# Sums of squares as a high and a low part, summed over heads by two single-pass matmuls behind the next unit's scores

### What is the reference?

```python
def l2norm(t):
    return t / jnp.maximum(jnp.linalg.norm(t, axis=-1, keepdims=True), 1e-12)

def attn_layer(x, Wqkv, qs, ksc, Wo):
    b, n, _ = x.shape
    qkv = x @ Wqkv
    q, k, v = jnp.split(qkv, 3, -1)
    q, k, v = (sh(q), sh(k), sh(v))
    q = l2norm(q) * qs
    k = l2norm(k) * ksc
    q = q * cos * scale + rotate_half(q) * sin * scale
    k = k * cos * inv + rotate_half(k) * sin * inv
    out = local_attention(q, k, v)
    return out.transpose(0, 2, 1, 3).reshape(b, n, INNER) @ Wo

def ffn_layer(x, g, bln, W1, b1, W2, b2):
    xn = (x - mu) / jnp.sqrt(var + 1e-05) * g + bln
    a, gate = jnp.split(xn @ W1 + b1, 2, -1)
    return a * jax.nn.gelu(gate, approximate=False) @ W2 + b2

for i in range(DEPTH):
    x = attn_layer(shift_tokens(x), Wqkv[i], q_scale[i], k_scale[i], Wo[i]) + x
    x = ffn_layer(shift_tokens(x), ...) + x
```

### What was edited?

The sum of squares `sqs` is split in a high part in fp32r, copied by ScalarE between the turn copy and the copy of the attended heads, and a low part, the difference, subtracted by GpSimd between the normalisation of the probabilities and the two sums of the rotation. TensorE sums both over the heads with two fp32r matmuls that accumulate in the same bank, in place of one f32 matmul. These two are placed after the scores of the next unit, not at the end of their own. To make room in memory, the product of the feed-forward part is written over the Gelu's output (`gg`), and a buffer of the expert phase moves.

```diff
+        blocks_r = sbuf("blocks_r", 128, F32R)
+        sq_hi = sbuf("sq_hi", 2 * T, F32R)
+        sq_lo = sbuf("sq_lo", 2 * T, F32R)
-        hh = take(3 * T).rearrange("p (j t) -> p j t", j=3)
...
             def norms(i):
-                need(pe, p["sqadd"], i + 1)
+                need(pe, p["sq_lo_pool"], i + 1)
                 need(pe, p["scale_dve"], i)
-                pe.matmul(bank[2][:, :], blocks_s[:, :], sqs[:, i % 2, :], start=True, stop=True).then_inc(p["n2_mm"], 1)
+                pe.matmul(bank[2][:, :], blocks_r[:, :], sq_hi[:, i % 2 * T:i % 2 * T + T], start=True, stop=False)
+                pe.matmul(bank[2][:, :], blocks_r[:, :], sq_lo[:, i % 2 * T:i % 2 * T + T], start=False, stop=True) \
+                    .then_inc(p["n2_mm"], 1)
...
                 if 0 <= un < NU:
                     scores(un)
+                if 0 <= i - 1 < 2 * NG:
+                    norms(i - 1)
                 if 0 <= i < 2 * NG:
                     project(i)
...
                 if 0 <= un - 1 < NU:
                     attend(un - 1)
-                if 0 <= i < 2 * NG:
-                    norms(i)
                 if u == 5 and 0 <= n - 1 < ROWS:
                     gate(n - 1, 2)
...
+            def square_high(i):
+                need(act, p["sqadd"], i + 1)
+                need(act, p["n2_mm"], i - 1)
+                act.activation(sq_hi[:, i % 2 * T:i % 2 * T + T], sqs[:, i % 2, :], ACT.Copy).then_inc(p["sq_hi_act"], 1)
...
                 if 0 <= un - 1 < NU:
                     turned_out(un - 1)
+                if 0 <= i < 2 * NG:
+                    square_high(i)
+                if 0 <= un - 1 < NU:
                     heads_out(un - 1)
...
                 for j, (f0, fn) in enumerate(FT):
                     need(act, p["fg_mm"], 3 * m + j + 1)
-                    need(act, p["hh_dve"], 3 * m)
+                    need(act, p["fy_mm"], m)
                     act.activation(gg[0:fn, j, :], bank[(7, 3, 4)[j]][0:fn, :], ACT.Gelu,
...
             def square_sum(i):
                 need(pool, p["sq_act"], i + 1)
+                need(pool, p["sq_lo_pool"], i - 1)
+                pool.tensor_tensor(sqs[:, i % 2, :], sqb[:, i % 2, 0, :], sqb[:, i % 2, 1, :], ALU.add).then_inc(p["sqadd"], 1)
+
+            def square_low(i):
+                need(pool, p["sq_hi_act"], i + 1)
                 need(pool, p["n2_mm"], i - 1)
-                pool.tensor_tensor(sqs[:, i % 2, :], sqb[:, i % 2, 0, :], sqb[:, i % 2, 1, :], ALU.add).then_inc(p["sqadd"], 1)
+                at_ = slice(i % 2 * T, i % 2 * T + T)
+                pool.tensor_tensor(sq_lo[:, at_], sqs[:, i % 2, :], sq_hi[:, at_].bitcast(F32), ALU.subtract) \
+                    .then_inc(p["sq_lo_pool"], 1)
...
                 if 0 <= i < 2 * NG:
+                    square_low(i)
                     rotate(i)
```

More of the change, by code:

```diff
@@ L123, in program @@
         xraw = sbuf("xraw", T)
-        ARENA = 38300
+        ARENA = 36136
         arena = sbuf("arena", ARENA)
@@ L234, in program @@
         ew2_s = take(E * H2).rearrange("p (e f) -> p e f", e=E)
+        ht = take(2 * 2 * T).rearrange("p (s h t) -> p s h t", s=2, h=2)
         assert at[0] <= phase_at
@@ L239, in program @@
         otok = take(NTOK).rearrange("p (m c) -> p m c", c=C)
-        ht = take(2 * 2 * T).rearrange("p (s h t) -> p s h t", s=2, h=2)
         sel = wq_hi[:, 0:DK * 128].rearrange("p (i h r) -> p i h r", i=DK, h=NH)
@@ L258, in program @@
                   "max_dve sub_dve sum_dve rec_dve rot_dve scale_dve resid_dve fxc_dve fmul_dve xh_dve hh_dve fres_dve "
-                  "split_hi split sqadd rotadd norm_pool xs_lo_pool")
+                  "split_hi split sqadd sq_hi_act sq_lo_pool rotadd norm_pool xs_lo_pool")
         wqkv_in, wo_in, w1_in, w2_in, lp_in = sem("wqkv_in"), sem("wo_in"), sem("w1_in"), sem("w2_in"), sem("lp_in")
@@ L602, in down @@
                 for j, (f0, fn) in enumerate(FT):
-                    mm = pe.matmul(bank[7][:, :], w2_s[0:fn, j, :], hh[0:fn, j, :], start=(j == 0), stop=(j == 2))
+                    mm = pe.matmul(bank[7][:, :], w2_s[0:fn, j, :], gg[0:fn, j, :], start=(j == 0), stop=(j == 2))
                 mm.then_inc(p["fy_mm"], 1)
@@ L1098, in _ @@
             dve.tensor_copy(identb[:, :], ident_s[:, :])
+            dve.tensor_copy(blocks_r[:, :], blocks_s[:, :])
             dve.tensor_copy(maskb[:, :], maskf)
@@ L1258, in gated @@
                 need(dve, p["fa_mm"], 3 * m + j + 1)
-                need(dve, p["fy_mm"], m)
-                dve.scalar_tensor_tensor(hh[0:fn, j, :], bank[(7, 3, 7)[j]][0:fn, :],
+                dve.scalar_tensor_tensor(gg[0:fn, j, :], bank[(7, 3, 7)[j]][0:fn, :],
                                          lp[0:fn, m // B, L_B1A + j:L_B1A + j + 1], gg[0:fn, j, :],
```

### What does the profiler show before the change?

How to read it: one execution, slowest core, us unless ns; L and a number is a source line. 1 busy time by engine, 2 the same in 40 slices (tenths; PEclk the granted TensorE clock), 3 DMA queues, 4 the chain that set the end, 5 groups by cost and what they waited for, 6 DMA issues and landing times.

```text
span 2130.3 us, 59295 instructions
## 1 busy us (share of the span) xinstructions
PE 1901.8 (89%) x24176; PEld 1226.0 (58%) x24176; DVE 1591.1 (75%) x2353; ACT 1332.0 (63%) x2323; POOL 1240.3 (58%) x1085
## 2 busy tenths in 40 slices
PE   6176899999999999999999999989999999788997
PEld 3034656666566666666666666656666666425774
DVE  3846778777777777777877887778778777447997
ACT  4354676666666676667666766666667666555444
POOL 1755665675556766557755577556675655202764
PEclk9688999999999999999999999999999999989999
DMA  3003444434543345434453344444444443210000
GB/s 122 0 0 74 116 114 105 99 94 109 132 103 94 97 112 136 103 94 98 111 135 97 94 101 111 121 101 99 103 97 105 114 102 92 57 46 1 1 1 21
DMA packets 110937, 187.12 MB, mean 88 GB/s; under 512 B 25678, under 2 KB 43724, under 8 KB 109772
## 3 DMA queue, kind: packets, MB, share of 16 engines
q1 hardware_dynamic: 110668, 183.32, 34.2%
HBM read 21.76 MB, written 1.05 MB: 11 GB/s over the span
## 4 chain that ended last, share of the span: by engine, by line
PE 57%; ACT 18%; DVE 10%; issue 6%; DMA 4%; POOL 3%; SPq 2%; ACTq 0%; DVEq 0%; POOLq 0%
PE bank L551 9%; PE bank L562 8%; PE bank L495 6%; PE bank L522 6%; ACT arena L899 4%; DMA arena<-xres 3%; DVE arena L1204 3%; PE bank L472 3%; PE bank L470 3%; PE bank L471 3%; ACT arena L893 2%; PE bank L730 2%; PE bank L720 2%; ACT arena L874 2%; PE bank L526 2%
## 5 line engine op out<-in xcount | busy, mean ns | idle before, releaser
L1204 DVE SCALAR_TENSOR_TENSOR arena<-bank,arena 128x512 f32<-128x512 f32 x768 | 515.9, 734 | 1.8 <-ACT arena L875 1.3
L1421 POOL TENSOR_TENSOR arena<-arena 128x512 f32<-128x512 f32 x192 | 243.9, 1270 | 286.5 <-ACT arena L875 286.5
L1431 POOL TENSOR_TENSOR arena<-arena 128x512 f32<-128x512 f32 x192 | 246.9, 1286 | 281.2 <-DVE arena L1204 281.2
L905 ACT ACTIVATE arena<-bank 128x512 f32<-128x512 f32 x192 | 114.7, 597 | 346.8 <-PE bank L551 346.8
L551 PEld LDWEIGHTS bank<-arena 128*64 128x64 f32 x6144 | 196.2, 138 | 200.2 <-ACT arena L899 122.3
L1218 DVE TENSOR_REDUCE arena<-bank 128x8 f32<-128x512 f32 x192 | 132.2, 689 | 236.7 <-PE bank L526 236.7
L551 PE MATMUL bank<-arena 128*64 128x64 f32 x6144 | 222.9, 226 | 52.2 <-ACT arena L899 52.2
L522 PEld LDWEIGHTS bank<-arena 128*32 128x32 f32 x12288 | 181.1, 110 | 146.4 <-issue 144.7
L1432 POOL TENSOR_TENSOR arena<-arena 128x512 f32<-128x512 f32 x192 | 257.5, 1341 | 0.0
L1212 DVE SCALAR_TENSOR_TENSOR arena<-bank,arena 128x1024 f32<-128x1024 f32 x192 | 233.7, 1217 | 17.4 <-POOL arena L1432 10.9
L1436 POOL TENSOR_TENSOR arena<-arena 128x512 f32<-128x512 f32 x192 | 200.5, 1044 | 64.1 <-DVE arena L1228 64.1
(11 more groups left out here) (244 smaller groups left out, 3763.4 us busy)
## 6 DMA issues: line engine op xcount, KB each, us to landing
arena<-arena SPq DMA_DIRECT2D x384, 128.0 KB, 2.3
arena<-arena SPq DMA_DIRECT2D x768, 64.0 KB
arena<-arena SPq DMA_DIRECT2D x96, 384.0 KB, 3.5
arena<-in_wqkv SPq DMA_DIRECT2D x6, 1536.0 KB, 7.6
arena<-arena SPq DMA_DIRECT2D x96, 96.0 KB, 3.6
arena<-in_wo SPq DMA_DIRECT2D x6, 512.0 KB, 4.8
xraw<-xres SPq DMA_DIRECT2D x24, 128.0 KB, 3.2
arena<-xres SPq DMA_DIRECT2D x24, 128.0 KB, 3.2
```

The source lines that it names most:

```text
L1204: ins = dve.scalar_tensor_tensor(t4[:, o, :], bank[a][:, :], lp[:, pi // GROUPS // B, gain:gain + 1], rot_s[:, at_ + t, :], ALU.mult, ALU. ...
L1421: pool.tensor_tensor(sqs[:, i % 2, :], sqb[:, i % 2, 0, :], sqb[:, i % 2, 1, :], ALU.add).then_inc(p["sqadd"], 1)
L1431: pool.tensor_tensor(dst[:, 0, :], t4[:, 0, :], t4[:, 1, :], ALU.subtract)
```

### How long did it take before?

| what | value |
|---|---|
| time, median of 3 runs | 2137.89 us (2137.58 to 2138.28) |
| profiled execution | 2132.16 us, span 2130.3 us |
| TensorE busy | 1901.8 us, 89% |
| VectorE busy | 1591.1 us, 75% |
| ScalarE busy | 1332.0 us, 63% |
| GpSimd busy | 1240.3 us, 58% |
| chain that ended last | TensorE 57%, ScalarE 18%, VectorE 10%, issue 6%, DMA 4%, GpSimd 3% |
| mean granted TensorE clock | 0.971 |

### Did it help?

Slower: a run takes 4.0% more time than it did.

The changed kernel takes 2222.19 us (median of 4 runs, 2220.85 to 2225.47) against 2138.09 us before (4 runs): a ratio of 1.0395, with a 95% interval from 1.0377 to 1.0413. It is 84.1 us slower. The forecast of 2180 us had the direction and, at +42 us, half of the size; the range (2145 to 2210) does not hold the time.

What follows compares the result with a forecast made beforehand. It took TensorE as the chain in most units and ScalarE in u = 6. Units summed to +1.8 us a row, times 24 = +43 us, plus 8 us for GpSimd, before slack; +42 us taken: 2180 us, range 2145 to 2210.

Steps and rivals of the forecast that it cites:

- slack: Whole kernel: after +43 us for the rows and +8 us for GpSimd, some unspecified slack; +42 us taken in all.
- u = 2 waits for its row's DMA and keeps its time: Unit 2 of each row: it waits for its row's DMA transfer, so its time does not change.
- That unit grows by about 3 us.: Gelu unit, u = 6: logarithm, table load, Gelu and what follows start 3.0 us later; +3.1 us a row in the sum.
- u = 0, 1 and 7 gain 0.6 us each: Units where TensorE ends last: two single passes, about 0.46 us, replace a 1.05 us norm; -1.8 us a row.
- u = 3 and 4 near zero: Units 3 and 4: the later logarithm eats the gain, leaving 0 and -0.1 us.
- u = 5, forecast to lose 0.6 us,: Unit 5, where the gate waits for ScalarE's values: about 0.6 us lost a row.
- GpSimd's extra pass, +8 us: GpSimd: about 1.29 us more a unit, mostly fitting; perhaps 1.5 us in each of 5 weight-splitting rows, +8 us.
- The rival named in the forecast: ScalarE's u = 6 delay partly absorbed, gain in six of eight units: 50 to 60 us faster, near 2085 us; chance faster 0.12.

### Why the prediction had the direction and half of the size

A unit here is one eighth of a row of the six-layer stack, measured from one end of attend to the next, and u is its number in the row; the Gelu falls in u = 6. ScalarE takes logarithm and exponential of the norm that TensorE makes. The forecast added up the units of a row, took it 24 times, and came to +42 us; 84.1 us were measured, and 90.1 us in the units of the two traces, whose spans differ by 89.1 us.

- **Main cause of the measured outcome: forecast right.** With the norm made behind the next unit's scores, ScalarE's logarithm of it comes 3 us later in the Gelu unit, and it stands ahead of the Gelu's table load, so the Gelu and all that waits for it come 3 us later. Shown: with the changed kernel's order turned in this unit alone (the Gelu first, then logarithm and exponential), the kernel took 2137.12 us instead of 2222.19, and the Gelu unit 10.83 us instead of 14.79 (10.85 before the change). With only the norm's place changed, and the old f32 matmul, the kernel took 2254.31 us. With only the split, and the norm at its old place behind attend, it took 2235.3 us for another reason: there TensorE waits for GpSimd's low part, and u = 4 and 7 grew by 1.0 and 1.2 us.
- **Where the missing half lies.** Against the sum, u = 2 cost 19 us more (0 forecast, 19.1 measured), u = 6 12 us more (24 x 3.1 = 74 forecast, 86.5 measured), the longer filling of the pipeline 7 us more (not in the sum), u = 0, 1 and 7 together and u = 5 about 5 us more each. No single term is the miss. The terms of the sum also came to 43 + 8 = 51 us, and 9 us were taken off for slack without a row to show it; no run showed such slack.
- **The step that failed by most: "u = 2 waits for its row's DMA and keeps its time".** It took 9.70 us, not 8.84, +19 us in all. The wait was seen and its growth put at nothing. The term left out is that the row's transfer can meet the loads of the next layer's weights, because the units between are shorter now. In one such unit the changed kernel issued it 8.3 us after the weights' load, where the kernel before left 10.7 us; it took 7.23 us where it had taken 2.96, with the DMA engines 96% busy where they had been 64%, and the next matmul, which forms the row's mean, took 2.08 us, not 1.13. The five units of this kind, one for each layer but the last, give 14.8 of the 19 us; in two of the five the kernel before had met the loads already (gaps of 9.6 and 9.8 us, transfers of 5.2 and 5.3 us), and these two grew by only 0.8 and 0.7 us. These are readings of the two traces; no run moved the load alone, so the cause is argued, not shown, and the other 4 us stay open. The u = 2 units lost as much, 9.68 us, with the Gelu put first, and 9.83 us without GpSimd's extra pass; with the place alone they took 9.18 us, with the split alone 9.08.
- **The step that was mis-sized: "That unit grows by about 3 us."** The delay itself did: in the six rows of the 22 without a half-clock stretch the Gelu unit takes 13.87 or 13.88 us, 3.03 us more than before. In the other 16 rows TensorE, idle for 3.36 us while it waits for the Gelu, is granted 1.2 of 2.4 GHz for 3.4 us soon after; in 11 of them the unit takes 14.64 to 14.71 us. In the other 5 a second half-clock stretch had begun before that wait, on the gate and the scores, and the unit takes 16.09 to 16.20 us. Over 22 rows, 22 x 3.03 = 66.6 us are the delay, and the other 20 of 86.5 us come with the clock, about 13 us after the wait and 7 us ahead of it. Before the change none of these units had such a stretch. The sum left the clock out altogether, and the miss is smaller than 20 us because it counted 24 rows of 3.1 us where 22 rows have both a Gelu and a norm.
- **u = 0, 1 and 7 gain 0.6 us each: right.** 8.60 to 8.02 us where nothing else intrudes, -38 us in all against a forecast of -43. The reason given, two single passes for one f32 matmul, bears only 0.4 us of the 0.6: with the old matmul at the new place these units already took 8.41 us.
- **u = 3 and 4 near zero: right** (+1.5 and -4.8 us in all). **u = 5, forecast to lose 0.6 us,** lost 0.9, +19 us. The place of the norm is its cause: with the place alone it took 8.84 us, with the split alone 8.08, with both 8.89, against 8.00 before. The reason given, that the gate waits there for ScalarE's copy of the values, is not what the traces show: ahead of attend in u = 5, VectorE ends last in the chain of either kernel. Why the later place costs VectorE 0.9 us there stays open.
- **GpSimd's extra pass, +8 us: too small.** Without that pass the kernel took 2204.41 us, so it costs 17.8 us; some 7 us of that are the longer filling of the pipeline (the first attended heads are copied at 213.1 us with the pass and at 205.7 without it).
- **The rival named in the forecast, that ScalarE's delay is partly absorbed and the kernel gets 50 to 60 us faster,** did not come: the delay was absorbed in no row. Nor would the kernel have been faster without it. With the Gelu first it is level with the one before (ratio 0.9987, interval 0.9974 to 1.0001), because u = 2, u = 5 and the filling of the pipeline give back what u = 0, 1, 4 and 7 win.

The sum as measured: +86.5 (u = 6) + 19.1 (u = 2) + 19.1 (u = 5) + 1.5 (u = 3) - 38.0 (u = 0, 1, 7) - 4.8 (u = 4) + 6.7 (start) = 90.1 us, which is the 89.1 us between the spans of the profiled executions, 2219.4 and 2130.3, within 1 us.

### What carries over to other kernels?

When a result is made later in a software pipeline, look in every kind of unit for what stands behind its reader in the reader's own order. Here the reader was cheap and early seven times in eight, and once in eight it stood ahead of two table loads and a Gelu; moving the Gelu in front of it cost nothing that the time shows and was worth 85 us. And when a delay leaves TensorE idle for some microseconds, price half-clock stretches as well: here they added 20 us to a delay of 67. A unit that waits for a transfer does not simply keep its time when the units before it get shorter: look at what else is in flight when the transfer is now issued.

A page's share of the chain by engine does not name the cause of a difference. GpSimd rose from 3% to 16% of the chain, yet taking its new work away gave back 18 of 84 us; it rose to 19% in the kernel that lost nothing.

### What did the runs show of the hardware?

- Both table loads take 1.28 us each, in all rows of both traces. "ScalarE activation tables: per-element evaluation and per-set limits" of the Trainium skill, in "What a function is on this engine", gives 1283 ns for one; the traces agree.
- The f32 norm of 128x512 costs 1.05 us of the chain right behind attend's 128x64 matmuls, and 0.2 us less by the units' times when it stands behind the scores and their mask. The two fp32r passes take 0.50 + 0.23 us when they start from a wait on GpSimd, and 0.46 us in a running stream.
- How many half-clock stretches a Gelu unit gets changes from row to row (none in 6 rows, one in 11, two in 5) though TensorE stands still for 3.35 to 3.37 us in each, so their cost is known only as a mean: 0.9 us per unit here. With the Gelu first, TensorE's longest wait in these units was 1.2 to 1.3 us, and 18 of the 22 had no such stretch.
